# Half of the last queries ahead of the values of pair 63, and expert 1 in the banks of the scores with its bias products behind its third tile

## The chip, the core and the metric

The kernel runs on one core of a Trainium2 chip. Its five engines work side by side, each through its own list of instructions, and wait for one another by semaphores: TensorE (PE: products, and PEld, the load of the operand that stays), VectorE (DVE), ScalarE (ACT), GpSimd (POOL) and SyncE (SP), which here issues all DMAs. The metric is the device time of one execution in microseconds (us), as the median of several runs.

## The reference, cut to what matters

One layer of a perceiver: 8 batches of 64 queries of width 512 attend to 1601 context tokens of width 384 with 16 heads of 32 (a softmax attention), then come a linear attention among the 64 rows of each batch, and a mixture of 8 experts of which each row takes the best two.

```python
x = x + xattn(layernorm(x), ctx)      # q,k,v; softmax(q k^T / sqrt(32)) v; Wo, bo
x = x + attn(layernorm(x))            # Q,K = elu(.)+1; (Q KV) / (Q sum K); Wo, bo
inputs = layernorm(x)
logits = einsum('bsd,ed->bse', inputs, Wg)
topw, sel = top_k(logits, 2)          # softmax over the two
cw = sum(one_hot(sel, 8) * softmax(topw)[..., None], axis=-2)
y = einsum('bsd,eod->bseo', inputs, We) + be
x = x + einsum('bseo,bse->bso', y, cw)
```

All products that decide accuracy are made of 16-bit halves: a value is split into a high and a low part, and a product of two values is three products of parts (`split_mm`).

## The kernel before

The 512 rows are 4 tiles (`TT`) of 128. The softmax attention runs as 64 pairs of heads, 8 (`NP`) for each batch. For a pair TensorE makes the scores of all tokens in four banks of its result memory (`banks[:, 0:4]`, the banks of the scores), VectorE takes their maxima and subtracts them, ScalarE makes the exponentials and their high half, GpSimd the low half (`pair_low`), and TensorE then makes the values of the pair (`pair_values`, L1112). The other four banks are a ring in which projections, and in the last batch the first steps of the second attention, go round (`FINAL`, `plan_of`): they fill TensorE's time while a pair waits for the other engines. Jobs take the ring's banks in turn, and a job starts when the one four places ahead has been emptied (`ring_free`). Counted from 1, the last batch holds pairs 57 to 64; in the step of pair 63 the job `("q2", 0)` makes half of the second attention's queries for the first 256 rows, in the step of pair 64 the job `("q2", 1)` the other half. Each has two column blocks of 12 products (`queries`). The last pair's values go in two parts (`PARTS`), each behind its own low part (`last_lows`, L1409).

Behind the last pair (`tail_tensor`) come the transposes of the attention's last rows, the first key-value products `kv`, the output projection, the second attention, its projection, the third norm, and the experts. An expert's tile (`zt_by`) is 12 products of 128 rows, 128 columns and 512 moving columns. Its result goes to a bank, and VectorE adds it to `xs` with the row's weight for this expert (`add_expert`, semaphore `acc_ok`). Weights come in by DMA, ScalarE makes their high half (L685), VectorE the low half (`weight_lo`, L426), and there are two slots for experts, `e_slots`.

The order around the change: TensorE makes expert 0 in banks 4 to 7 (`ODD`), with the gate's logits (bank 0) in between; VectorE computes the gate's weights from the logits (`gating`, weights `cw`). Then TensorE transposes the weights of the four tiles to 8 rows (L623), ScalarE copies them (L679, `cwt`), and TensorE makes the four bias products, weights by the 8 rows of `be`, in banks 0 to 3 (L629). Expert 1 follows in banks 4 to 7, each tile behind VectorE's sum of the bias product of that tile, and the loop over experts 2 to 7 follows that, in the low and the high banks in turn. In every expert's tile TensorE waits until `acc_ok` has a count that frees the bank.

SyncE issues the DMAs in one order. The load of the weights number 1 (`stage_weight`) takes the rows of `be` and `wg` along; the next in its list is `stack_keys`, 12 DMAs that put a chunk of keys where TensorE reads them.

## Time and profile before

| | us |
|---|---|
| median of 3 runs | 736.92 (734.93 to 737.14) |
| the profiled execution, its own time | 738.43 |
| its span, first to last instruction | 736.2 |
| TensorE busy | 706.7 (96%) |
| VectorE busy | 547.6 (74%) |
| ScalarE busy | 478.2 (65%) |
| GpSimd busy | 316.8 (43%) |
| mean granted TensorE clock | 0.988 |

Times in the rows below are microseconds from the span's start. A group of instructions shows its start, its length, engine, line and operation, what it writes and reads with shapes, and in brackets how long its engine was idle before it and what ended that. Records of products overlap: a product of 512 columns is 0.38 us long in the records, but the next starts 0.22 after it. The granted clock is the share of TensorE's full speed that the chip gave it, 1.00 or 0.50. A single-precision product is two records. The last batch fills the span from about 510, the experts from 639 to its end.

### The profile page before, as it was taken

What the parts mean: (1) busy time and instruction counts of PE and PEld (TensorE: products, weight loads), DVE (VectorE), ACT (ScalarE), POOL (GpSimd) and SP (SyncE); (2) the same over time, 40 slices, a digit from 0 to 9 for tenths busy, and PEclk for the clock granted to TensorE, in tenths of its full rate; (3) what the DMA queues carried; (4) which work ended last, traced back from release to release, by engine and by line L of the source; (5) the groups of instructions that cost most, each with busy time, mean ns of one, the idle gap of its engine ahead of it and who ended that gap; (6) DMA issues with size and microseconds to landing.
All of it is one profiled execution on the core that took longest, in us unless ns stands there. A gap on an engine that the chain in (4) does not pass through costs nothing.

```text
span 736.2 us, 17976 instructions
## 1 busy us (share of the span) xinstructions
PE 706.7 (96%) x7468; PEld 533.4 (72%) x7468; DVE 547.6 (74%) x898; ACT 478.2 (65%) x729; POOL 316.8 (43%) x119
## 2 busy tenths in 40 slices
PE   3998999999999999999999999989998899999998
PEld 2586888888888888888888888878765657544443
DVE  6555878878787888878788877869888887764552
ACT  4536878877887897788789778868857733111220
POOL 2305634755773475367347536733324373100000
PEclk9999999999999999999999999999999999989999
DMA  8532363446236344723643473554443131002201
GB/s 324 160 73 69 78 212 91 114 93 214 70 77 208 86 106 89 222 69 75 179 121 83 91 220 74 131 133 127 126 126 82 49 107 53 24 8 106 101 13 57
DMA packets 40701, 81.70 MB, mean 111 GB/s; under 512 B 21544, under 2 KB 21672, under 8 KB 38832
## 3 DMA queue, kind: packets, MB, share of 16 engines
q1 hardware_dynamic: 40624, 80.61, 39.6%
q8 instruction: 57, 0.93, 0.6%
q14 instruction: 20, 0.16, 0.1%
HBM read 38.33 MB, written 1.05 MB: 53 GB/s over the span
## 4 chain that ended last, share of the span: by engine, by line
PE 86%; DVE 6%; ACT 2%; DMA 2%; POOL 1%; issue 1%; SPq 1%; POOLq 0%; ACTq 0%; DVEq 0%
PE banks L327 68%; PE banks L1112 6%; PE banks L1089 6%; PE banks L1127 2%; DVE probs L1392 2%; DVE tile_mx L1380 1%; DMA kv_mem<-in_wq 1%; PE banks L1097 1%; PE banks L1102 1%; PE banks L543 1%; ACT probs L1257 1%; DVE kv_mem L1373 1%; PE banks L629 1%; PE banks L463 1%; POOL wkv_lo L421 1%
## 5 line engine op out<-in xcount | busy, mean ns | idle before, releaser
L1024 POOL TENSOR_TENSOR pp<-probs,pp 124x1664 f16<-124x1664 f32 x63 | 210.7, 3345 | 269.1 <-ACT pp L1253 269.1
L327 PE MATMUL banks<-wkv_hi,ctx_hi 128*124 128x256 f16 (+1 forms) x624 | 172.5, 276 | 0.0
L327 PE MATMUL banks<-wkv_hi,ctx_lo 128*124 128x256 f16 (+1 forms) x624 | 170.9, 274 | 0.0
L327 PE MATMUL banks<-wkv_lo,ctx_hi 128*124 128x256 f16 (+1 forms) x624 | 170.8, 274 | 0.0
L1380 DVE TENSOR_REDUCE tile_mx<-banks 124x128 f32<-124x1664 f32 x64 | 121.0, 1890 | 47.5 <-PE banks L1089 47.5
L327 PE MATMUL banks<-ctx_hi,wkv_hi 128*128 128x403 f16 x384 | 129.5, 337 | 0.0
L327 PE MATMUL banks<-ctx_lo,wkv_hi 128*128 128x403 f16 x384 | 129.2, 336 | 0.0
L327 PE MATMUL banks<-ctx_hi,wkv_lo 128*128 128x403 f16 x384 | 129.1, 336 | 0.0
L1392 DVE TENSOR_TENSOR probs<-banks,mx_row 124x1664 f32<-124x1664 f32 x63 | 118.3, 1878 | 2.8 <-ACT mx_row L1244 2.2
L1257 ACT ACTIVATE probs<-probs 124x1664 f32<-124x1664 f32 x63 | 100.2, 1591 | 18.4 <-DVE probs L1392 18.2
L1253 ACT CAST pp<-probs 124x1664 f16<-124x1664 f32 x63 | 99.4, 1577 | 0.0
L327 PEld LDWEIGHTS banks<-wkv_hi,ctx_hi 128*124 128x124 f16 (+1 forms) x624 | 84.7, 136 | 4.9 <-DVE o_mem L1418 0.2
L327 PEld LDWEIGHTS banks<-wkv_lo,ctx_hi 128*124 128x124 f16 (+1 forms) x624 | 84.7, 136 | 2.3
L327 PEld LDWEIGHTS banks<-wkv_hi,ctx_lo 128*124 128x124 f16 (+1 forms) x624 | 84.6, 136 | 0.0
L1216 ACT CAST kv_mem<-banks 124x512 f16<-124x512 f32 (+2 forms) x128 | 63.5, 496 | 28.8 <-PE banks L327 28.1
L1373 DVE TENSOR_TENSOR kv_mem<-banks,kv_mem 124x512 f16<-124x512 f32 (+2 forms) x128 | 73.4, 574 | 11.0 <-ACT kv_mem L1216 10.8
L1014 POOL TENSOR_TENSOR ctx_lo<-ctx_raw,ctx_hi 128x1612 f16<-128x1612 f32 x23 | 74.9, 3257 | 3.2 <-ACT ctx_hi L1279 3.2
L1112 PE MATMUL banks<-kv_mem,pp 124*128 124x65 f16 x1638 | 60.8, 194 | 2.5 <-POOL pp L1024 2.5
L1089 PE MATMUL banks<-q,kv_mem 96*128 96x64 f16 x1664 | 59.0, 193 | 2.6 <-DMA kv_mem<-kst 2.1
L1112 PEld LDWEIGHTS banks<-kv_mem,pp 124*128 124x128 f16 x1638 | 58.7, 98 | 3.6 <-issue 2.7
L327 PEld LDWEIGHTS banks<-ctx_hi,wkv_lo 128*128 128x128 f16 x384 | 37.6, 98 | 28.9 <-issue 0.7
L1089 PEld LDWEIGHTS banks<-q,kv_mem 96*128 96x128 f16 x1664 | 53.2, 98 | 3.3 <-issue 2.2
(170 smaller groups left out, 1037.3 us busy)
## 6 DMA issues: line engine op xcount, KB each, us to landing
ctx_raw<-in_ctxt SPq DMA_DIRECT2D x24, 806.0 KB, 6.5
kv_mem<-kst SPq DMA_DIRECT2D x192, 100.8 KB, 2.2
kv_mem<-zt_hi SPq DMA_DIRECT2D x128, 100.8 KB, 2.2
ctx_raw<-in_we SPq DMA_DIRECT2D x8, 1024.0 KB, 4.8
kv_mem<-zt_lo SPq DMA_DIRECT2D x64, 100.8 KB, 2.2
q<-q_all SPq DMA_DIRECT2D x96, 16.0 KB, 1.9
xs<-in_x SPq DMA_DIRECT2D x4, 256.0 KB, 3.9
kv_mem<-in_wq SPq DMA_DIRECT2D x1, 1024.0 KB, 8.5
```

The source lines that it names most:

```text
L327: mm = nc.tensor.matmul(dst, (lh, ll)[a], (rh, rl)[b], start=first and i == 0, stop=last and i == n - 1)
L1014: nc.gpsimd.tensor_tensor(ctx_lo[:, par, k, :], raw[:, k, :], ctx_hi[:, par, k, :], ALU.subtract).then_inc(ctx_lo_ok, 1)
L1024: nc.gpsimd.tensor_tensor(p_lo, pair_of(n), p_hi, ALU.subtract).then_inc(p_lo_ok, 1)
L1089: mm = nc.tensor.matmul(st[:, t * P + 64 * s:t * P + 64 * s + 64], k3[0:96, 4 * (q % 2) + 2 * (g % 2) + s, t * TK:t * TK + P], q3[0:96, b ...
L1112: mm = nc.tensor.matmul(head_of(bank, s), src[0:w, 2 * t + s].rearrange("p a q -> p (a q)"), vx[0:w, t, g, VH * s:VH * s + 2 * HD + 1], st ...
L1127: mm = nc.tensor.matmul(scores[:, c, :], w_mem[:, a, k, c * P:(c + 1) * P], (zt_hi, zt_lo)[b][:, k, :], start=first and i == 0, stop=last ...
L1216: return nc.scalar.copy(v_hi[0:m, t0:t0 + nt, 8 * hf:8 * hf + 8, :], ring[0:m, bank, 0:nt * 256].rearrange("p (t g f) -> p t g f", t=nt, g=8))
L1253: nc.scalar.copy(p_hi, pair_of(n)).then_inc(p_hi_ok, 1)
L1257: nc.scalar.activation(pair_of(n), pair_of(n), ACT.Exp, scale=SCALE / (WS * WS)).then_inc(exp_ok, 1)
L1373: return nc.vector.tensor_tensor(v_lo[0:m, t0:t0 + nt, 8 * hf:8 * hf + 8, :], ring[0:m, bank, 0:nt * 256].rearrange("p (t g f) -> p t g f" ...
L1380: nc.vector.tensor_reduce(tile_mx[0:TK, :], st[0:TK].rearrange("p (t q) -> p q t", t=NT), AX.X, ALU.max).then_inc(tile_mx_ok, 1)
L1392: nc.vector.tensor_tensor(probs2[0:TK, n % 2].rearrange("p (t q) -> p t q", t=NT), st[0:TK].rearrange("p (t q) -> p t q", t=NT), mx_row[0: ...
```

## The change

1. In the last batch the first column block of `("q2", 1)`, 12 products, is made before the values of pair 63, in the bank that the job will take. The job itself then makes only the second block.
2. Expert 1 goes to banks 0 to 3, behind expert 0 without the gate's products in between: tiles 2 and 3 first, then one transpose, then tile 0, then the bias products, then tile 1. Bank 1 is the last, because only there the result stands behind the bias sums.
3. The gate's weights are written into `cwp`, 128 columns that are cleared first, with tile t's 8 weights at column 32t. One transpose puts them at rows 32t, so each bias product reads 8 rows that lie in another group of 32 rows of the array. `be` is loaded four times, to those rows. The products go to banks 4 to 7.
4. VectorE makes the low half of expert 2's weights ahead of expert 1's sums, adds tiles 2, 3 and 0, then the four bias products, then tile 1. Counts in the waits follow that order, and the loop's waits get stricter ones.

```diff
--- before.py
+++ after.py
@@ -150,7 +150,7 @@
 
         ot_hi, ot_lo = (q_all[:, i].rearrange("p (h s) t -> p h s t", h=2) for i in range(2))
         rowb = sb("rowb", [P, 2, D])
-        be_sb = ctx_raw[0:E, 2 * KD * D:2 * KD * D + D]
+        be_sb = ctx_raw[:, 2 * KD * D:2 * KD * D + D]
         behind = 2 * KD * D + D
         wg_raw = ctx_raw[:, behind:behind + KD * E].rearrange("p (k e) -> p k e", k=KD)
         wg_hl = ctx_raw[:, behind + KD * E:behind + 2 * KD * E].bitcast(F16).rearrange("p (h k e) -> p h k e", h=2, k=KD)
@@ -158,7 +158,8 @@
         bo2_row = late(D)
         m8 = late(TT * 8).rearrange("p (t e) -> p t e", t=TT)
         gate = late(8 * TT).rearrange("p (i t) -> p i t", i=8)
-        cwt = late(TT * P)[0:E].rearrange("e (t p) -> e t p", t=TT)
+        cwp = late(P).rearrange("p (t e) -> p t e", t=TT)
+        cwt = late(P)
         bqk = sb("bqk", [P, 2, KD])
         braw = sb("braw", [P, 3, KD])
         bvr = sb("bvr", [P, 2, 2])
@@ -371,7 +372,8 @@
             src = (wop, wk2, wv2, wq2, wo2)[w] if w < NW else we[w - NW]
             sp.dma_start(stages[w % 2], src).then_inc(st_in[w % 2], 16)
             if w == 1:
-                sp.dma_start(be_sb, be).then_inc(be_in, 16)
+                for t in range(TT):
+                    sp.dma_start(be_sb[32 * t:32 * t + E, :], be).then_inc(be_in, 16)
                 sp.dma_start(wg_raw, wg).then_inc(wg_in, 16)
 
 
@@ -482,10 +484,10 @@
                             [(w_slots[0][0][:, 2 * a + b, :], w_slots[0][1][:, 2 * a + b, :]) for a, b in order],
                             hf != 1, hf != 0)
 
-        def queries(tp, i, bank, between=None):
+        def queries(tp, i, bank, between=None, columns=(0, 1)):
 
             s = slice(tp * 256, tp * 256 + 256)
-            for c in (2 * i, 2 * i + 1):
+            for c in (2 * i + j for j in columns):
                 mm = split_mm(bank[:, (c % 2) * 256:(c % 2) * 256 + 256],
                               [(w_slots[3][0][:, k, c * P:(c + 1) * P], w_slots[3][1][:, k, c * P:(c + 1) * P]) for k in range(KD)],
                               [(zt_hi[:, k, s], zt_lo[:, k, s]) for k in range(KD)], between=between if c % 2 else None, at=6)
@@ -508,7 +510,7 @@
                 return rows_to_zt(i, dst, phi_k)
             if kind == "q2":
                 pe.wait_ge(lo2_ok, 4)
-                return queries(0, i, dst, between)
+                return queries(0, i, dst, between, (1,) if i else (0, 1))
             pe.wait_ge(lo2_ok, 2 if kind == "kk" else 3)
             pe.wait_ge(ring_free, after_final(("zt", i)))
             return zt_by(w_slots[1 if kind == "kk" else 2], i, dst, between)
@@ -618,24 +620,30 @@
                          [(wg_hl[:, 0, k, :], wg_hl[:, 1, k, :]) for k in range(KD)]).then_inc(lg_full, 1)
             first_expert(2)
             first_expert(3)
+
+            def second_expert(t):
+                zt_by(e_slots[1], t, banks[:, t, :]).then_inc(moe_full, 1)
+
+            pe.wait_ge(lo2_ok, NW + 2)
+            second_expert(2)
+            second_expert(3)
             pe.wait_ge(cw_ok, 1)
+            pe.wait_ge(acc_ok, 1)
+            nc.tensor.transpose(banks[:, ODD, 0:P], cwp.rearrange("p t e -> p (t e)"), ident).then_inc(cwt_full, 1)
+            second_expert(0)
+            pe.wait_ge(be_in, 16 * TT)
+            pe.wait_ge(cwt_ok, 1)
+            pe.wait_ge(acc_ok, TT)
             for t in range(TT):
-                mm = nc.tensor.transpose(banks[0:E, 1, t * P:(t + 1) * P], lg[:, 15, t, :], ident)
-            mm.then_inc(cwt_full, 1)
-            pe.wait_ge(be_in, 16)
-            pe.wait_ge(lo2_ok, NW + 2)
-            pe.wait_ge(cwt_ok, 1)
-            for t in range(TT):
-                nc.tensor.matmul(banks[:, t, :], cwt[:, t, :], be_sb, start=True, stop=True).then_inc(be_full, 1)
-            for t in range(TT):
-                pe.wait_ge(acc_ok, TT + t + 1)
-                zt_by(e_slots[1], t, banks[:, ODD + t, :]).then_inc(moe_full, 1)
+                e = slice(32 * t, 32 * t + E)
+                nc.tensor.matmul(banks[:, ODD + t, :], cwt[e, :], be_sb[e, :], start=True, stop=True).then_inc(be_full, 1)
+            second_expert(1)
             with pe.Fori(1, E // 2) as j:
                 for p in range(2):
                     pe.wait_ge(lo2_ok, j * 2 + (NW + 1 + p))
                     for t in range(TT):
 
-                        pe.wait_ge(acc_ok, j * 8 + (4 * p + t + 1))
+                        pe.wait_ge(acc_ok, j * 8 + (4 * p + (1, 4, 3, 4)[t]))
                         zt_by(e_slots[p], t, banks[:, 4 * p + t, :]).then_inc(moe_full, 1)
 
         def ot_high(bg, hf, bank):
@@ -676,7 +684,7 @@
             act.wait_ge(d_ok, 1)
             nc.scalar.activation(gate[:, 3, :], gate[:, 2, :], ACT.Exp).then_inc(e_ok, 1)
             act.wait_ge(cwt_full, 1)
-            nc.scalar.copy(cwt, banks[0:E, 1, :].rearrange("e (t p) -> e t p", t=TT)).then_inc(cwt_ok, 1)
+            nc.scalar.copy(cwt, banks[:, ODD, 0:P]).then_inc(cwt_ok, 1)
             with act.Fori(0, (E - 2) // 2) as j:
                 for p in range(2):
                     act.wait_ge(moe_full, j * 8 + (4 * p + 4))
@@ -874,20 +882,28 @@
                 dve.wait_ge(moe_full, t + 1)
                 nc.vector.scalar_tensor_tensor(xs[:, t, :], banks[:, ODD + t, :], lg[:, 14, t, 0:1], xs[:, t, :],
                                                ALU.mult, ALU.add).then_inc(acc_ok, 1)
+            weight_lo(dve, NW + 2, NW + 3)
+
+            def add_second(n, t):
+                dve.wait_ge(moe_full, TT + n + 1)
+                dve.wait_ge(acc_ok, TT if n < 3 else 3 * TT - 1)
+                nc.vector.scalar_tensor_tensor(xs[:, t, :], banks[:, t, :], lg[:, 14, t, 1:2], xs[:, t, :],
+                                               ALU.mult, ALU.add).then_inc(acc_ok, 1)
+
+            for n, t in enumerate((2, 3, 0)):
+                add_second(n, t)
             for t in range(TT):
                 dve.wait_ge(be_full, t + 1)
-                dve.wait_ge(acc_ok, t + 1)
-                nc.vector.tensor_tensor(xs[:, t, :], banks[:, t, :], xs[:, t, :], ALU.add).then_inc(acc_ok, 1)
+                dve.wait_ge(acc_ok, 2 * TT - 1)
+                nc.vector.tensor_tensor(xs[:, t, :], banks[:, ODD + t, :], xs[:, t, :], ALU.add).then_inc(acc_ok, 1)
+            add_second(3, 1)
 
             def add_expert(e, bank, t):
                 dve.wait_ge(moe_full, e * TT + (t + 1))
-                dve.wait_ge(acc_ok, e * TT + (t + 1))
+                dve.wait_ge(acc_ok, e * TT + TT)
                 nc.vector.scalar_tensor_tensor(xs[:, t, :], banks[:, bank + t, :], lg[:, 14, t, bass.ds(e, 1)], xs[:, t, :],
                                                ALU.mult, ALU.add).then_inc(acc_ok, 1)
 
-            weight_lo(dve, NW + 2, NW + 3)
-            for t in range(TT):
-                add_expert(1, ODD, t)
             weight_lo(dve, NW + 3, NW + 4)
             with dve.Fori(1, E // 2 - 1) as j:
                 for p in range(2):
@@ -911,9 +927,10 @@
                 return a.unsqueeze(2).to_broadcast([P, TT, E])
 
             L, eq, key, one1, l2, eq2, key2, one2, c1, c2 = (lg[:, i, :, :] for i in range(10))
-            cw, cws = lg[:, 15, :, :], lg[:, 14, :, :]
+            cw, cws = cwp[:, :, 0:E], lg[:, 14, :, :]
             first, second, delta, ex, den, w1, w2 = (gate[:, i, :] for i in range(7))
             revs = rev.unsqueeze(1).to_broadcast([P, TT, E])
+            step(nc.vector.memset(cwp, 0.0))
             dve.wait_ge(lg_full, TT)
             step(nc.vector.tensor_scalar(L, banks[:, 0, 0:TT * E].rearrange("p (t e) -> p t e", t=TT), 1.0 / WS, None, ALU.mult))
             for t in range(TT):
@@ -1179,6 +1196,9 @@
                         if final and job[0] == "pv" and 3 <= g < NP - 2:
                             pe.wait_ge(diff_ok, i * NP + (g + 2))
                             pair_scores(pe, i, g + 2)
+                        if final and job == ("pv", NP - 2):
+                            pe.wait_ge(ring_free, n0 + (n + 1 - RING + 1))
+                            queries(0, 1, ring[:, (n + 1) % RING, :], columns=(0,))
                         pe.wait_ge(ring_free, n0 + (n - RING + 1))
                         if job[0] == "pv" and final and g == NP - 1:
                             mm = pair_values(job[1], ring[:, n % RING, :], pe)
```

What stands where, by engine. TensorE at pair 63 (line 1112, now 1129, with `pp`: values of pair 63; without: of pair 64; zt by ctx_lo: the last queries). Before:

```order
L1102 MATMUL banks<-cst,mx 128x128 [waits mx_ok]
L1112 MATMUL banks<-kv_mem,pp 128x65 [waits p_lo_ok,p_hi_ok,ring_free]
L1112 MATMUL banks<-kv_mem,pp 128x65 x25
L327 MATMUL banks<-zt_hi,ctx_lo 128x256 [waits lo2_ok,ring_free]
...
L1112 MATMUL banks<-kv_mem 128x65 [waits last_lo,ring_free]
L1112 MATMUL banks<-kv_mem 128x65 x13
L1112 MATMUL banks<-kv_mem 128x65 [waits last_lo]
```

Now:

```order
L1119 MATMUL banks<-cst,mx 128x128 [waits mx_ok]
L328 MATMUL banks<-zt_hi,ctx_lo 128x256 [waits ring_free]
...
L1129 MATMUL banks<-kv_mem,pp 128x65 [waits p_lo_ok,p_hi_ok,ring_free]
L1129 MATMUL banks<-kv_mem,pp 128x65 x25
L328 MATMUL banks<-zt_hi,ctx_lo 128x256 [waits lo2_ok,ring_free]
...
L1129 MATMUL banks<-kv_mem 128x65 [waits last_lo,ring_free]
L1129 MATMUL banks<-kv_mem 128x65 x13
L1129 MATMUL banks<-kv_mem 128x65 [waits last_lo]
```

Twelve query products moved from behind the values of pair 63 to ahead of them; the ring's wait moved along.

TensorE from expert 0 (weights in ctx_hi) to expert 2 (again ctx_hi; expert 1 is in ctx_lo). Before:

```order
L327 MATMUL banks<-ctx_hi,zt_hi 128x512 [waits zt_ok]
...
L623 MATMUL banks<-cst,kv_mem 8x128 [waits cw_ok]
L623 MATMUL banks<-cst,kv_mem 8x128 x3
L629 MATMUL banks<-ctx_raw,kv_mem 128x512 [waits cwt_ok,lo2_ok,be_in]
L629 MATMUL banks<-ctx_raw,kv_mem 128x512 x3
L327 MATMUL banks<-ctx_lo,zt_hi 128x512 [waits acc_ok]
...
L638 ISA [waits lo2_ok]
```

Now:

```order
L328 MATMUL banks<-ctx_hi,zt_hi 128x512 [waits zt_ok]
...
L328 MATMUL banks<-ctx_lo,zt_hi 128x512 [waits lo2_ok]
...
L632 MATMUL banks<-cst,kv_mem 128x128 [waits acc_ok,cw_ok]
L328 MATMUL banks<-ctx_lo,zt_hi 128x512 x2
...
L639 MATMUL banks<-ctx_raw,kv_mem 128x512 [waits acc_ok,cwt_ok,be_in]
L639 MATMUL banks<-ctx_raw,kv_mem 128x512 x3
...
L646 ISA [waits lo2_ok]
L328 MATMUL banks<-ctx_hi,zt_hi 128x512 [waits acc_ok]
```

Two tiles of expert 1 stand ahead of the transpose, one between it and the bias products, one behind these.

VectorE behind expert 0's sums (banks with kv_mem: sums with a weight; without: bias sums; lines 426 and 428: low halves of experts 2 and 3). Before:

```order
L875 SCALAR_TENSOR_TENSOR xs<-banks,kv_mem,xs 128x512 [waits moe_full] x3
L880 TENSOR_TENSOR xs<-banks,xs 128x512 [waits acc_ok,be_full] x4
L426 SCALAR_TENSOR_TENSOR ctx_hi<-ctx_raw,ctx_hi 128x2048 [waits hi2_ok]
L885 SCALAR_TENSOR_TENSOR xs<-banks,kv_mem,xs 128x512 [waits acc_ok,moe_full] x4
L426 SCALAR_TENSOR_TENSOR ctx_lo<-ctx_raw,ctx_lo 128x2048 [waits hi2_ok]
```

Now:

```order
L883 SCALAR_TENSOR_TENSOR xs<-banks,kv_mem,xs 128x512 [waits moe_full] x3
L428 SCALAR_TENSOR_TENSOR ctx_hi<-ctx_raw,ctx_hi 128x2048 [waits hi2_ok]
L890 SCALAR_TENSOR_TENSOR xs<-banks,kv_mem,xs 128x512 [waits acc_ok,moe_full] x3
L898 TENSOR_TENSOR xs<-banks,xs 128x512 [waits acc_ok,be_full] x4
L890 SCALAR_TENSOR_TENSOR xs<-banks,kv_mem,xs 128x512 [waits acc_ok,moe_full]
L428 SCALAR_TENSOR_TENSOR ctx_lo<-ctx_raw,ctx_lo 128x2048 [waits hi2_ok]
```

The bias sums moved behind the low half of expert 2 and three of expert 1's sums.

## Rows read from the trace of the kernel before

**Rows 1.** Busy time by stretch, PE: stretch, length, busy (records), granted clock, DMA.

```profile
488.50:490.60 2.10, 0.00 (x1) 1.00 0.91 215
491.90:495.20 3.30, 3.30 (x17) 0.50 0.03 6
578.50:580.50 2.00, 0.01 (x1) 1.00 0.00 0
580.60:583.90 3.30, 2.93 (x34) 0.50 0.01 2
584.00:588.50 4.50, 3.81 (x52) 1.00 0.01 4
655.70:662.40 6.70, 6.70 (x14) 0.50 0.15 23
```

**Rows 2.** Chain that ended last, its end: start, us, engine, line, records.

```profile
653.15 4.69 PE banks L629 x8
657.84 75.10 PE banks L327 x336
```

**Rows 3.** Timeline of PE, expert 1: start, us, engine, line, out<-in, records.

```profile
651.80 0.60 PE L623 MATMUL banks<-cst,kv_mem 128*8 128x128 f32 x4
...
670.47 0.59 PE L327 MATMUL banks<-ctx_hi,zt_hi 128*128 128x512 f16 x2
```

**Rows 4.** Timeline of DVE, 650 to 675.

```profile
650.91 2.73 DVE L875 SCALAR_TENSOR_TENSOR xs<-banks,kv_mem,xs 128x512 f32<-128x512 f32 x4
654.28 0.69 DVE L880 TENSOR_TENSOR xs<-banks,xs 128x512 f32<-128x512 f32 x1 [0.65 <-PE banks L629]
655.14 0.69 DVE L880 TENSOR_TENSOR xs<-banks,xs 128x512 f32<-128x512 f32 x1 [0.17 <-PE banks L629]
...
672.70 2.29 DVE L426 SCALAR_TENSOR_TENSOR ctx_lo<-ctx_raw,ctx_lo 128x2048 f16<-128x2048 f32 x1 [1.27 <-ACT ctx_lo L685]
```

**Rows 5.** Timeline of ACT: a 128x128 copy, and an expert's high half.

```profile
554.91 0.27 ACT L1244 COPY mx_row<-banks 128x128 f32<-128x128 f32 x1 [2.29 <-PE banks L1102]
555.07 0.61 ACT L1212 ACTIVATE kst<-banks,bqk 128x403 f16<-128x403 f32 x1
...
670.75 1.91 ACT L685 ACTIVATE ctx_lo<-ctx_raw 128x2048 f16<-128x2048 f32 x1 [15.93 <-PE banks L327]
```

**Rows 6.** Timelines around pair 63: PE, then DVE, then ACT.

```profile
578.23 0.27 PE L1102 MATMUL banks<-cst,mx 128*128 128x128 f32 x1
580.97 1.59 PE L1112 MATMUL banks<-kv_mem,pp 124*128 124x65 f16 x26 [2.46 <-POOL pp L1024]
...
585.66 0.27 PE L327 MATMUL banks<-zt_hi,ctx_lo 128*128 128x256 f16 x1
585.77 0.95 PE L1112 MATMUL banks<-kv_mem 124*128 124x65 f16 x26
...
588.51 1.06 PE L474 MATMUL banks<-cst,o_all 128*128 128x128 f32 x8 [0.70 <-ACT o_all L1231]
...
577.98 0.68 DVE L712 SCALAR_TENSOR_TENSOR ctx_lo<-banks,rowb 128x512 f32<-128x512 f32 x1
...
583.53 0.96 DVE L1409 TENSOR_TENSOR kv_mem<-probs,kv_mem 124x768 f16<-124x768 f32 x1 [0.51 <-ACT kv_mem L1265]
...
585.97 0.88 DVE L707 TENSOR_SCALAR kv_mem<-banks,braw 128x256 f32<-128x256 f32 x2
...
586.76 0.21 ACT L1223 COPY o_mem<-banks 64x66 f32<-64x66 f32 x1
```

**Rows 7.** Timeline of SP, be to the keys; PE behind the keys.

```profile
482.43 0.38 SPq L374 DMA_DIRECT2D ctx_raw<-in_be  x1
482.86 0.37 SPq L375 DMA_DIRECT2D ctx_raw<-in_wg  x1
483.34 7.55 SPq L361 DMA_DIRECT2D kv_mem<-kst  x12
...
490.60 0.92 PE L1089 MATMUL banks<-q,kv_mem 96*128 96x64 f16 x26 [2.15 <-DMA kv_mem<-kst]
```

## The prediction

> **What bounds the kernel now.** I read the clock by stretch first. TensorE's granted clock is 1.00 nearly everywhere and falls to 0.50 (1.2 instead of 2.4 GHz) in places; three concern this change [rows 1]: at 491.9, after 2.10 us without a product; at 580.6, after 2.00 us and more without one; and at 655.7, in the middle of the four bias products, which feed 8 of the array's 128 rows. Next the chain that ended last: its two last pieces of length are the bias products, 4.69 us, and the experts behind them, 75.10 us in which TensorE waits for nothing [rows 2]. So from 651.80 on TensorE sets the end.
>
> There the timeline shows what the change is after [rows 3]: the gate's transposes start at 651.80, expert 2 at 670.47. These 18.67 us hold four tiles of expert 1. A tile at full speed takes (657.84 + 75.10 - 670.47) / 24 = 2.60 us (24 tiles of six experts), so 10.4 us are work and 8.3 are not: the transposes, the wait for ScalarE's copy, 4.6 us of bias products, and some 2.3 us because expert 1's first products run at 0.50 until about 662.4 [rows 1].
>
> **The end: expert 1.** After the change the products of its tiles 2 and 3 follow expert 0 directly: banks 2 and 3 were emptied before the gate's logits were made, and expert 1's low half is GpSimd's, split ahead of the last norms. They run 651.80 to 657.00, cover the gating's tail, and make room for one transpose instead of four, which ends near 657.3. ScalarE's copy lies under tile 0 (657.1 to 659.7); so the old wait goes.
>
> The four bias products then stand at 659.75. At the full clock one takes 0.86 us (the second result was added 0.86 after the first [rows 4]), so 3.43 one after the other; wholly side by side, 0.86. Each is two records of 0.43 (8 records for 4). If a row group's second record goes along with the next group's first, it is 5 x 0.43 = 2.1 us. No row shows products of different row groups standing alternately, so 0.86 to 3.43 is the bound, and I take 2.1. By the Trainium skill ("TensorE: Matmul & The Clock Gate", Part 3: Packing small matmuls) four products on four row groups ran 3.07 times as fast as one after the other. That would make an estimate of 1.1 us, inside the bound; no run here shows it. With tile 1 behind, TensorE is ready for expert 2 at 663.2, 664.5 or 665.8.
>
> But VectorE is late next. Its order puts the low half of expert 2's weights ahead of expert 1's sums, and that waits for ScalarE, which now gets to it only after the later copy. Copy at 657.30; the next operation starts 0.16 after a 128x128 copy [rows 5]: 657.47. The high half takes 1.91 [rows 5], and VectorE starts 0.04 after its end [rows 4, 5]: 659.4. Low half 2.29, three sums at 2.73 / 4 = 0.68 each, two bias sums at 0.69 less what overlaps [rows 4]: 665.1. Expert 2's first tile waits for exactly this second bias sum (the count 9 is 4 of expert 0, 3 of expert 1, 2 of the bias), with 0.1 for the wake-up 665.2. So expert 2 starts at 665.2, whichever way the bias products overlap, at 665.9 if they don't. Its tile 1 waits for all 12 sums, three further ones of about 0.7, done near 667.1, before it is due at 667.8. Behind that the loop's stricter counts ask for sums that end more than a microsecond before their tile. The gain is 670.47 - 665.2 = 5.3 us, bounds -1.0 (fourth rival) and 5.5.
>
> The clearing of cwp, 128x128, stands before VectorE's wait for the logits and costs nothing; without that cover it would lengthen the gating, whose weights TensorE asks for only behind two more tiles, so it would cost nothing either.
>
> **The half queries before pair 63.** TensorE waits 2.46 us for GpSimd's low half before the values of pair 63 [rows 6]. Twelve products of 0.11 (585.66 to 585.77 [rows 6]) are 1.31 us. They need the bank that VectorE empties at 577.98 + 0.68 = 578.66, so they run about 578.75 to 580.1 and fit before 580.97. With the clock kept up, the last values' inputs then are what is late: VectorE's second low part, 583.53 + 0.96 = 584.49, against 585.77 now. But behind those values nothing waits for TensorE: VectorE is at work until the second queries' columns (585.97 + 0.88), which could start 0.15 earlier at most, and ScalarE's copy of the last rows (586.76) stands behind its own scaling of pair 63. The transposes at 588.51 come perhaps 0.05 earlier. Gain 0.05, bounds -0.1 and 0.2.
>
> The idle time isn't gone, it is spread: about 1.0 us before the second part of the last values, 0.9 before the first products of keys and values (they wait for pair 63's sums, just ahead of 585.97), 1.6 before the transposes. That is 3.5 us in the 5 from 583.5 to 588.5, where TensorE now rests 0.7 [rows 1]. After rests of 2.0 and 2.1 the clock was at 0.50 each time, so I expect the fall here, ahead of work that bounds. The Trainium skill ("TensorE: Matmul & The Clock Gate", the table under Why this matters for your kernels) warns of just that: idle gaps between bursts bring back the slow clock. The trace agrees, 0.50 after each of the two long rests; by that rule a fall moves from where it was free to the transposes. Price: eight transposes at half speed bring ScalarE's first copy 0.43 late (4 x 0.11, by eight in 1.06 [rows 6]) and the second 0.86 less the 0.4 it waits anyway: +0.5 us; bounds 0 and 2.1 (first rival).
>
> **The extra DMAs.** be now goes out four times, and SyncE is not free there: be, wg and the next keys follow each other without a pause, 0.43 for the issue of be [rows 7]. Three more move the keys by 1.29 us, and TensorE already waits 2.15 for them at 490.60 [rows 7]. What is in front of them is the load of a whole weight, wk, and the DMA engines are at 0.91 in that wait [rows 1], so most of the delay is spent in a queue that was there already: +0.2, bounds 0 and 1.3.
>
> **Sum.** -5.3 - 0.05 + 0.5 + 0.2 = -4.65 against the profiled execution's 738.43 (span 736.2 and 2.2 around it): 733.8. That execution was 1.51 above the median of 736.92 (734.93 to 737.14), less than one fall of the clock on the path costs; the same sum on the median gives 732.3.
>
> **Rivals.**
> First: the clock stays low until the output projection. Then the four key-value products also double, 1.0 us more in front of the projection, and its first 3 us lose a half (a fall near 587 and 6.7 us of low clock, as behind 655.7, end near 594, 3 us after the projection starts): +2.1 in place of 0.5, 733.9. For it: after 655.7 the clock stayed low for 6.7 us, though TensorE was busy all the while [rows 1]. Against it: at 580.6 to 583.9 the work at half speed was enough to lift it [rows 1].
> Second: the keys come the full 1.29 late: 733.4. For it: the keys follow each other at SyncE's pace. Against it: the busy DMA engines.
> Third: the bias products run one after the other and the clock falls in them as now. Expert 2 starts at 659.75 + 3.43 + 2.60 + 2.3 = 668.1 and the gain is 2.4: 735.2. For it: the fall at 655.7 came in just these products. Against it: then they stood behind a pause.
> Fourth, on the other side: the fall comes as the first bias product starts, all four take 1.71 (0.86 doubled), 6.8 us, and tile 1 loses its 2.3 behind them. Expert 2 starts at 659.75 + 6.8 + 2.6 + 2.3 = 671.5, 1.0 later than now: 738.6. It decides only if the products neither overlap nor start at the full clock; dense tiles right in front speak against it.
> That the half queries don't fit (a bank emptied after 579.6 instead of 578.66) would delay pair 63 by the excess, and there is slack of 0.9 us.
>
> **How the numbers follow.** Forecast 0.50 (732.3, own range 730.8 to 733.0), first rival 0.20, second 0.08, third 0.17, fourth 0.05. The range 730.8 to 735.2 takes in the first two rivals and half of the third. About 0.3%, 2.2 us, is what a measurement of this kernel can tell from no change: faster by more is below 734.7. That holds for the forecast, the first and second rival and a fifth of the third, 0.80. The rest is within 0.3%, 0.16, but for the fourth with a late key or a longer fall on top, 0.04.
>
> **What would show it.** Right: expert 2 starts about 5.3 us nearer to 651.80, TensorE idle up to a microsecond before it with VectorE's bias sum as releaser, the clock at 1.00 from 651 on; the values of pair 63 at full speed but the transposes no earlier. Wrong: records of the bias products 3.4 us long in sum, a clock of 0.50 behind 659, a wait for the keys longer than 2.5 us, or a rest before the transposes after which the clock is still 1.00.

## The result and the profile after

| | before | after |
|---|---|---|
| median, us (20 runs each) | 736.46 (731.31 to 739.12) | 733.89 (729.34 to 736.06) |
| ratio after / before | | 0.9969, interval 0.9954 to 0.9983 |
| the profiled execution: its time, span | 738.43, 736.2 | 729.34, 727.1 |
| mean granted clock | 0.988 | 0.993 |

The change gains 0.31%, 2.3 us (1.3 to 3.4). I had forecast 4.65, so the gain is half of it. The time, 733.89, lies inside the range of 730.8 to 735.2, but outside the forecast's own (730.8 to 733.0), and within a tenth of a microsecond of the first rival's 733.9.

The profiled execution of the changed kernel is the lowest of its 20, 9.1 us below that of the kernel before. Most of this is not the change: pair 63's values start 6.63 us earlier (580.97 [rows 6], now 574.34), behind work that the change leaves alone but for three small DMAs. By the timelines of TensorE 2.9 us of it stand before the first scores, 1.7 near 60 and 2.1 near 490; at these two places the clock fell in the kernel before and not in this execution. So I read the two stretches that the change touches each from its own start.

**Expert 1.** Timeline of TensorE in the changed kernel, expert 1 to expert 2; it answers to [rows 3].

```profile
647.95 0.59 PE L328 MATMUL banks<-ctx_lo,zt_hi 128*128 128x512 f16 x2
...
653.14 0.27 PE L632 MATMUL banks<-cst,kv_mem 128*128 128x128 f32 x1
...
655.93 1.14 PE L639 MATMUL banks<-ctx_raw,kv_mem 8*128 8x512 f32 x8
...
661.35 0.61 PE L328 MATMUL banks<-ctx_hi,zt_hi 128*128 128x512 f16 x2 [1.58 <-DVE xs L898]
```

Expert 1 follows expert 0 at 647.95 and expert 2 starts at 661.35: 13.40 us, where the gate's transposes stood 18.67 ahead of expert 2. Gain 5.27. The four bias products take 1.14 in the records (4.69 before [rows 2]). TensorE then rests 1.58 us, and VectorE ends that rest. Timelines of VectorE and, below, of ScalarE in the same stretch [rows 4, 5]:

```profile
655.63 2.29 DVE L428 SCALAR_TENSOR_TENSOR ctx_hi<-ctx_raw,ctx_hi 128x2048 f16<-128x2048 f32 x1 [5.78 <-ACT ctx_hi L693]
657.84 2.06 DVE L890 SCALAR_TENSOR_TENSOR xs<-banks,kv_mem,xs 128x512 f32<-128x512 f32 x3
660.01 2.48 DVE L898 TENSOR_TENSOR xs<-banks,xs 128x512 f32<-128x512 f32 x4
```

```profile
653.45 0.27 ACT L687 COPY kv_mem<-banks 128x128 f32<-128x128 f32 x1 [9.40 <-PE banks L632]
653.69 1.91 ACT L693 ACTIVATE ctx_hi<-ctx_raw 128x2048 f16<-128x2048 f32 x1
```

The chain is the predicted one: copy, high half, low half, three sums, two bias sums, expert 2. From expert 2 on the experts take 62.48 (end of the chain that ended last):

```profile
661.35 62.48 PE banks L328 x288
```

**Pair 63 to the second attention.** Timeline of TensorE [rows 6]; L476 are the transposes that stood at 588.51 before, the L328 here the output projection, L465 the transposes of keys and values behind it.

```profile
574.34 0.95 PE L1129 MATMUL banks<-kv_mem,pp 124*128 124x65 f16 x26 [0.77 <-POOL pp L1041]
...
577.92 0.54 PE L1129 MATMUL banks<-kv_mem 124*128 124x65 f16 x12 [0.80 <-DVE kv_mem L1429]
579.24 1.16 PE L528 MATMUL banks<-ctx_lo,o_all 64*128 64x129 f32 x8 [0.78 <-DVE o_mem L1438]
581.83 1.94 PE L476 MATMUL banks<-cst,o_all 128*128 128x128 f32 x8 [1.44 <-ACT o_all L1251]
583.70 2.09 PE L528 MATMUL banks<-ctx_lo,o_all 64*128 64x129 f32 x8
585.72 6.76 PE L328 MATMUL banks<-w_mem,q_all 128*128 128x512 f16 x24
...
594.85 0.66 PE L465 MATMUL banks<-cst,kv_mem 128*128 128x128 f32 x4 [0.73 <-DVE kv_mem L312]
```

The wait of 2.46 is 0.77 and the values of pair 63 take 0.95 instead of 1.59. Behind them stand rests of 0.80, 0.78 and 1.44, and then everything on the path is slow: the transposes 1.94 (1.06 before), L528 2.09 (1.16 at full clock just above), the projection 6.76 (5.35 before). By stretch [rows 1]:

```profile
576.90:581.70 4.80, 1.91 (x28) 1.00 0.01 3
581.90:588.50 6.60, 6.60 (x23) 0.50 0.12 38
588.70:594.80 6.10, 5.42 (x34) 1.00 0.48 156
651.00:661.30 10.30, 8.78 (x44) 1.00 0.22 64
```

TensorE at work for 1.91 of 4.80 us, then 6.6 us at 0.50, though it is busy all the while. The last row is the expert stage, where the clock holds. From pair 63's first product to L465 it is 594.85 - 574.34 = 20.51 us; in the kernel before 17.74 (580.97 to 598.71). So 2.77 of the 5.27 are given back, and 2.50 is left, about what all the runs show (2.3).

### The profile page after: what moved, and what is told of

It is laid out like the page before. It is cut to its first block, busy times and chain, and to the rows that moved or that the text cites. A ratio compares the mean times of both kernels' runs of the same rounds, so it can differ in the third digit from the quotient of the medians.

```text
span 727.1 us, 17966 instructions
## 1 busy us (share of the span) xinstructions
PE 699.1 (96%) x7465; PEld 529.8 (73%) x7465; DVE 547.2 (75%) x899; ACT 477.9 (66%) x729; POOL 317.3 (44%) x119
## 4 chain that ended last, share of the span: by engine, by line
PE 86%; DVE 7%; ACT 3%; issue 2%; SPq 1%; DMA 1%; POOL 0%; ACTq 0%; DVEq 0%; POOLq 0%
PE banks L328 67%; PE banks L1129 6%; PE banks L1106 6%; PE banks L1144 2%; DVE tile_mx L1400 1%; DVE probs L1412 1%; PE banks L1114 1%; PE banks L1119 1%; PE banks L545 1%; PE banks L528 1%; DVE kv_mem L1393 1%; ACT probs L1277 1%; PE banks L465 1%; DMA bvr<-in_bvp 0%; PE banks L1139 0%
## 5 line engine op out<-in xcount | busy, mean ns | idle before, releaser
L328 PE MATMUL banks<-wkv_hi,ctx_hi 128*124 128x256 f16 (+1 forms) x624 | 171.8, 275 | 0.0
L328 PE MATMUL banks<-wkv_hi,ctx_lo 128*124 128x256 f16 (+1 forms) x624 | 170.1, 273 | 0.0
L328 PE MATMUL banks<-wkv_lo,ctx_hi 128*124 128x256 f16 (+1 forms) x624 | 170.1, 273 | 0.0
L328 PE MATMUL banks<-ctx_hi,wkv_hi 128*128 128x403 f16 x384 | 128.6, 335 | 0.0
L328 PE MATMUL banks<-ctx_hi,wkv_lo 128*128 128x403 f16 x384 | 128.4, 334 | 0.0
L328 PE MATMUL banks<-ctx_lo,wkv_hi 128*128 128x403 f16 x384 | 128.4, 334 | 0.0
L328 PEld LDWEIGHTS banks<-wkv_hi,ctx_hi 128*124 128x124 f16 (+1 forms) x624 | 84.2, 135 | 4.8 <-DVE o_mem L1438 0.2
L328 PEld LDWEIGHTS banks<-wkv_lo,ctx_hi 128*124 128x124 f16 (+1 forms) x624 | 84.2, 135 | 2.3
L328 PEld LDWEIGHTS banks<-wkv_hi,ctx_lo 128*124 128x124 f16 (+1 forms) x624 | 84.1, 135 | 0.0
L328 PEld LDWEIGHTS banks<-ctx_hi,wkv_lo 128*128 128x128 f16 x384 | 37.4, 97 | 28.5
```

What stands on the lines that cost most here:

```text
L328: mm = nc.tensor.matmul(dst, (lh, ll)[a], (rh, rl)[b], start=first and i == 0, stop=last and i == n - 1)
```

## The experiments

Theory FALL: the half queries free nothing and spread the rest, so the clock falls ahead of work that bounds. Rivals: KEYS, the extra loads of `be` hold the keys up; PHASE, the missing part has to do neither with the half queries nor with the keys, because the expert stage gains less in most executions than in the profiled one; ORDER, the new order around pair 63 costs or gains by itself. One table first, worked out from the timelines of TensorE: A is pair 63's first product to the transposes of keys and values (both kernels' pair starts when GpSimd's low half is done), with the stretch in which the clock was at 0.50; B is expert 1's first product (in the kernel before the gate's transposes) to expert 2's.

| kernel | ratio to before, interval | A, us | clock low | B, us |
|---|---|---|---|---|
| before | 1 | 17.74 | 580.6 to 583.9 | 18.67 |
| after | 0.9969 (0.9954 to 0.9983) | 20.51 | 581.8 to 588.6 | 13.40 |
| e1_half_queries | 1.0040 (1.0012 to 1.0069) | 21.47 | 583.0 to 593.4 | 18.68 |
| e2_expert1 | 0.9951 (0.9929 to 0.9973) | 18.92 | 587.5 to 591.4 | 13.4 |
| e3_be_late | 0.9975 (0.9951 to 0.9999) | 21.15 | 582.5 to 593.5 | 13.4 |
| e4_filled | 0.9951 (0.9927 to 0.9975) | 17.68 | none | 13.4 |
| e5_sums_first | 0.9962 (0.9941 to 0.9983) | 21.23 | 584.0 to 594.5 | 12.10 |
| e6_old_order_filled | 0.9939 (0.9913 to 0.9964) | 20.60 | 577.9 to 581.2 | 12.1 |
| e7_filled_sums | 0.9896 (0.9860 to 0.9933) | 17.68 | none | 12.1 |
| e8_half_filled | 0.9978 (0.9954 to 1.0002) | 17.69 | none | 18.67 |
| e9_old_order_filled2 | 0.9897 (0.9874 to 0.9921) | 17.68 | none | 12.09 |
| e10_filled_sums_again | 0.9888 (0.9863 to 0.9912) | 17.68 | none | 12.10 |
| e11_one_group | 0.9985 (0.9965 to 1.0005) | 21.59 | 586.0 to 596.0 | 14.22 |

**The half queries alone, on the kernel before.**

```diff
+                        if final and job == ("pv", NP - 2):
+                            pe.wait_ge(ring_free, n0 + (n + 1 - RING + 1))
+                            queries(0, 1, ring[:, (n + 1) % RING, :], columns=(0,))
...
-                return queries(0, i, dst, between)
+                return queries(0, i, dst, between, (1,) if i else (0, 1))
```

> Only the half queries are moved ahead of the values of pair 63; expert 1 and the bias products stay as before. Theory FALL (the rests now stand ahead of the transposes, and TensorE's clock falls there): slower than before by 2 to 3 us, ratio 1.003 to 1.004; the first transposes of the last rows come within 0.1 us of where they stood, counted from the values of pair 63, and the granted clock is 0.50 in them and into the projection. Rival KEYS (what is missing of the gain is lost to the four loads of be ahead of the keys) and rival PHASE (the expert stage gains less in most executions than in the profiled one): no change here, ratio 1.000, clock 1.00 in the transposes or a fall that costs under 0.5 us.

739.12 us against 735.38, 2.9 us slower by the ratio, and the interval leaves out 1, the forecast of KEYS and PHASE. Clock by stretch, and the timeline of TensorE:

```profile
580.00:582.90 2.90, 1.32 (x22) 1.00 0.02 6
583.00:593.40 10.40, 8.96 (x32) 0.51 0.09 25
```

```profile
584.82 1.94 PE L474 MATMUL banks<-cst,o_all 128*128 128x128 f32 x8 [1.44 <-ACT o_all L1234]
...
588.71 7.72 PE L327 MATMUL banks<-w_mem,q_all 128*128 128x512 f16 x24
```

This part of the change, alone, is a loss; the low clock lasts to 593.4, 4.7 us into the projection (5.35 in the kernel before, 7.72 here).

**Expert 1 alone.** The changed kernel without the lines above.

> The changed kernel with the half queries put back behind the values of pair 63. FALL: the expert stage keeps its 5.3 us and nothing is given back, ratio 0.993 to 0.994 (4.5 to 5.3 us faster than before), clock 1.00 in the transposes. KEYS and PHASE: as the changed kernel, ratio about 0.997 (2.3 us faster).

731.46 us, ratio 0.9951, a gain of 3.6, where FALL said 0.993 to 0.994, KEYS and PHASE 0.997. The interval takes in both, so the ratio alone doesn't decide. The trace shows why the gain is less than FALL's: in this order too a fall came, later and shorter, behind the transposes and in the projection:

```profile
578.70:586.20 7.50, 5.52 (x84) 1.00 0.01 3
587.50:591.40 3.90, 3.90 (x15) 0.56 0.04 14
```

```profile
587.25 1.72 PE L528 MATMUL banks<-ctx_lo,o_all 64*128 64x129 f32 x8
588.90 6.41 PE L328 MATMUL banks<-w_mem,q_all 128*128 128x512 f16 x24
```

A is 18.92, so 1.2 of the 5.27 goes, and 4.1 is left. The old order doesn't protect the clock either: in the kernel before the low stretch (580.6 to 583.9) left A within 0.06 us of its value at full clock, here it lies on the path. B speaks against PHASE: it is 13.4 in each of the four traces with the changed kernel's expert stage, and 18.67 or 18.68 in each of the three with that of before.

**The loads of `be` late.** Four DMAs moved from ahead of the keys to behind the last pair's rows:

```diff
-                for t in range(TT):
-                    sp.dma_start(be_sb[32 * t:32 * t + E, :], be).then_inc(be_in, 16)
                 sp.dma_start(wg_raw, wg).then_inc(wg_in, 16)
...
             sp.dma_start(bo2_row, bo2.to_broadcast([P, D])).then_inc(last_row_in, 16)
+            for t in range(TT):
+                sp.dma_start(be_sb[32 * t:32 * t + E, :], be).then_inc(be_in, 16)
```

> The changed kernel with the four loads of be issued behind the last pair, where SyncE has nothing else to do, so none stands ahead of the keys. FALL: as the changed kernel, ratio about 0.997, and TensorE's wait for the keys (1.70 us in the changed kernel, 2.15 before) is at most 0.3 us shorter. KEYS: the wait is 1.3 us or more shorter and the ratio 0.994 to 0.995. PHASE: 0.997.

0.9975, as the changed kernel, where KEYS said 0.994 to 0.995. TensorE's wait for the keys, in the changed kernel and here, and the issue of `be` in the changed kernel (SyncE):

```profile
477.55 1.39 SPq L376 DMA_DIRECT2D ctx_raw<-in_be  x4
...
485.63 0.92 PE L1106 MATMUL banks<-q,kv_mem 96*128 96x64 f16 x26 [1.70 <-DMA kv_mem<-kst]
```

```profile
488.82 0.92 PE L1106 MATMUL banks<-q,kv_mem 96*128 96x64 f16 x26 [1.66 <-DMA kv_mem<-kst]
```

1.70 with all four loads ahead, 1.66 with none, where KEYS wanted a difference of 1.3: KEYS falls as the cause of the missing 2 us. That the three more loads cost nothing isn't shown: with one load ahead the wait was 1.68 to 2.15 in three traces, with four 1.70 to 2.60 in nine, 2.29 or more in seven of these. A few tenths are not excluded.

**Idle products in the rests.** 3 products ahead of the second part of pair 64's values, 3 ahead of `kv(0)` and 6 behind it, into a bank that nobody reads then; the rest is the changed kernel (`idle_products(n)` is n of the products written out below it). In e8_half_filled the same on top of e1_half_queries.

```diff
+                    if t:
+                        idle_products(3)
                     last_pe.wait_ge(last_lo, PARTS.index(t) + 1)
...
+            for _ in range(3):
+                nc.tensor.matmul(banks[:, 2, :], zt_hi[:, 0, 0:P], w_slots[3][0][:, 0, :], start=True, stop=True)
             pe.wait_ge(ring_free, N0_LAST + n_final - 2)
             kv(0)
+            for _ in range(6):
+                nc.tensor.matmul(banks[:, 2, :], zt_hi[:, 0, 0:P], w_slots[3][0][:, 0, :], start=True, stop=True)
```

> The changed kernel with products whose result nobody reads put into TensorE's rests: 3 ahead of the second part of the last values, 3 ahead of the first key-value products and 6 behind them (12 x 0.22 us, into an empty bank). FALL: the clock is 1.00 in the transposes and the 2 to 3 us come back, ratio 0.993 to 0.994. KEYS and PHASE: as the changed kernel, 0.997, or worse by the products' length.

> The kernel before with the half of the last queries moved ahead (e1_half_queries, 1.004 against the kernel before) and with the same 3, 3 and 6 idle products in the rests; expert 1 as before. Theory FALL: what the move costs is the low clock alone, so the ratio comes back to 0.999 to 1.001, the clock is 1.00 in the transposes and the projection, and the stretch from pair 63's first product to the transposes of keys and values is 17.7 us (before 17.74, e1_half_queries 21.47). Rival ORDER (the order itself costs 3 us, as the second half of the pair now stands behind more work): 1.004 still, and 20 us or more.

e4_filled: 730.84 us, 0.9951; the interval takes in FALL's 0.993 to 0.994 and the rivals' 0.997, so the traces decide. Clock and TensorE's timeline:

```profile
576.20:583.70 7.50, 7.17 (x85) 1.00 0.01 3
583.70:593.80 10.10, 9.14 (x56) 1.00 0.17 37
```

```profile
583.70 1.06 PE L476 MATMUL banks<-cst,o_all 128*128 128x128 f32 x8
584.69 1.16 PE L528 MATMUL banks<-ctx_lo,o_all 64*128 64x129 f32 x8
586.16 5.35 PE L328 MATMUL banks<-w_mem,q_all 128*128 128x512 f16 x24 [0.32 <-DVE q_all L703]
```

Every product on the path is back at its full speed, and A is 17.68, 0.06 below the kernel before. It isn't the profiled execution alone: the mean granted clock of its 12 executions was 0.993 to 0.998 (median 0.995), in those of e3_be_late, where the rests stay empty, 0.985 to 0.995 (median 0.987). e8_half_filled came to 0.9978 with A at 17.69: the 2.9 us that the move had cost are gone, and its interval and that of e1_half_queries don't touch. By A the clock accounts for all of it; ORDER's 20 us and 1.004 did not come.

**The sums ahead of the split.** The text below words the edit wrongly, its numbers stand: what moves is VectorE's low half of expert 2 (2.29 us), from ahead of expert 1's sums to behind the first two of them.

```diff
-            weight_lo(dve, NW + 2, NW + 3)
...
             for n, t in enumerate((2, 3, 0)):
+                if n == 2:
+                    weight_lo(dve, NW + 2, NW + 3)
                 add_second(n, t)
```

> The changed kernel, with VectorE's three weighted additions of expert 0 (2.06 us, first output tile group) moved behind the two sums of expert 1 with its bias on tiles 2 and 3. In the changed kernel TensorE stands 1.58 us ahead of expert 2 until those sums have emptied the banks. Theory SUMS (the rest is VectorE's order alone): the rest falls to 0.2 us or less, the stretch from expert 1's first product to expert 2's from 13.40 to about 12.0 us, and the time by 1.4 us, a ratio to the kernel before of 0.9955 to 0.996 where the changed kernel had 0.9969 to 0.9975. Rival OTHER (something else is due as late, the next bank's reader or the split of expert 2's weights): the rest stays above 1 us, ratio 0.997.

0.9962, B 12.10. TensorE's rest ahead of expert 2 and VectorE's order:

```profile
664.89 0.60 PE L328 MATMUL banks<-ctx_hi,zt_hi 128*128 128x512 f16 x2 [0.27 <-DVE xs L898]
```

```profile
655.59 0.75 DVE L888 SCALAR_TENSOR_TENSOR xs<-banks,kv_mem,xs 128x512 f32<-128x512 f32 x1 [0.89 <-PE banks L328]
658.18 0.75 DVE L888 SCALAR_TENSOR_TENSOR xs<-banks,kv_mem,xs 128x512 f32<-128x512 f32 x1 [1.84 <-PE banks L328]
660.48 2.29 DVE L428 SCALAR_TENSOR_TENSOR ctx_hi<-ctx_raw,ctx_hi 128x2048 f16<-128x2048 f32 x1 [1.55 <-ACT ctx_hi L693]
```

Two sums now run while VectorE would wait for ScalarE. The rest is 0.27 (1.58), where SUMS said 0.2 or less and OTHER above 1: a gain of 1.30 in the trace. The interval of the ratio is too wide to show it alone.

**Both, in either order around pair 63.** e7_filled_sums and e10_filled_sums_again are one kernel: fill and sums first. The two others have the old order of the queries, with the idle products in its rests.

> The changed kernel, its order kept, with the sums first (e5_sums_first) and 3, 3 and 6 idle products in TensorE's rests around pair 63 (e4_filled, which had 0.9951 against the kernel before). Theories FALL and SUMS: both gains add up, 0.9951 - 0.0019 = 0.993, about 730 us where the kernel before has 735.4, and no fall of the clock from pair 63 to the output projection. If the sums are worth nothing: 0.995. If the clock falls elsewhere in its place: 0.995 and a low clock in another stretch.

> The changed kernel with the old order around pair 63 (all last queries behind the pair's first part), with the sums first as in e5_sums_first, and with TensorE's three rests there (2.46, 0.52 and 1.44 us) filled with 9, 2 and 6 idle products whose result nobody reads. Theory FALL (the clock is all that the order around pair 63 decides): the clock is 1.00 from pair 63 to the end of the projection and the ratio is that of e7_filled_sums to within 0.001, about 0.993. Rival ORDER (the earlier half of the queries is itself worth 1.7 us, hidden so far by the clock): this kernel is 0.0023 above e7_filled_sums, about 0.9955.

> As e6_old_order_filled, but with the 9 idle products where they belong, in the rest of 2.46 us ahead of the values of pair 63 (in e6_old_order_filled they stood ahead of the values of pair 64 and delayed these by 2 us). Old order around pair 63, 2 and 6 idle products in the two later rests, sums first. Theory FALL: the clock is 1.00 from pair 63's values to the end of the projection, the stretch from pair 63's first product to the transposes of keys and values is 17.7 us as in e4_filled and e7_filled_sums (17.68), and the ratio is within 0.002 of that of e10_filled_sums_again, since the earlier queries save nothing by themselves. Rival ORDER (the earlier queries are worth 1.7 us once the clock holds): 19.4 us, and 0.0023 above e10_filled_sums_again.

> The kernel of e7_filled_sums once more, for more runs beside the others of this call: 0.9896 there from five runs. Theories FALL and SUMS give 0.993, e7_filled_sums alone 0.9896; I expect 0.990 to 0.993. If the two gains did not add up: 0.995.

e6_old_order_filled (0.9939, interval 0.9913 to 0.9964) decides nothing: my 9 products stood ahead of pair 64's values and held these up by 2 us, and the rest of 2.47 stayed empty:

```profile
578.28 1.59 PE L1139 MATMUL banks<-kv_mem,pp 124*128 124x65 f16 x26 [2.47 <-POOL pp L1045]
```

Mended in e9_old_order_filled2 it gave 0.9897 beside 0.9888 of the new order, 729.31 and 729.37 us, and A was 17.68 in both. Their first products and L465:

```profile
581.30 0.95 PE L1137 MATMUL banks<-kv_mem,pp 124*128 124x65 f16 x26 [0.53 <-POOL pp L1045]
...
598.98 0.66 PE L465 MATMUL banks<-cst,kv_mem 128*128 128x128 f32 x4 [0.73 <-DVE kv_mem L312]
```

```profile
578.61 0.95 PE L1139 MATMUL banks<-kv_mem,pp 124*128 124x65 f16 x26 [0.77 <-POOL pp L1045]
...
596.29 0.66 PE L465 MATMUL banks<-cst,kv_mem 128*128 128x128 f32 x4 [0.73 <-DVE kv_mem L312]
```

At full clock the move of the half queries is worth nothing, neither way. Both kernels beat the changed one: 7 to 8 us below the kernel before, with intervals that end below its interval. By A and B their gain is 0.06 + 6.57 = 6.6 us, 0.991, which both intervals take in. FALL and SUMS had added up ratios to 0.993; e7_filled_sums (0.9896) still takes that in, e10_filled_sums_again (0.9888, up to 0.9912) doesn't. In e9_old_order_filled2 the 9 products of e6_old_order_filled that stood ahead of pair 64's values are left out, and 9 stand ahead of pair 63's values:

```diff
+                        if final and job == ("pv", NP - 2):
+                            for _ in range(9):
+                                nc.tensor.matmul(ring[:, n % RING, :], zt_hi[:, 0, 0:P], w_slots[3][0][:, 0, :], start=True, stop=True)
```

**The bias products on one row group.**

All four products read the first 8 rows, so tiles 1 to 3 get tile 0's bias, and their own is left out; number and shape of the products stay.

```diff
-                e = slice(32 * t, 32 * t + E)
+                e = slice(0, E)
```

> The changed kernel, but each of the four bias products reads the first 8 rows (row group 0), so all of them take tile 0's weights and the bias of the other tiles is not the reference's; number and shape of the products are as they were. Theory GROUPS (the four row groups make them run side by side): one after the other they take 3.4 us in the records in place of 1.14, or up to 6.8 with the clock at 0.50; of the 2.3 us more, 1.6 go into TensorE's rest ahead of expert 2, so that expert 2 starts about 0.7 us later at the full clock, ratio 0.001 above the changed kernel (0.9969 to 0.9975), and 3 us or more later if the clock falls in them. Rival SHORT (the products are short for another reason than the groups): 1.1 us still, nothing changes.

```profile
662.22 3.70 PE L639 MATMUL banks<-ctx_raw,kv_mem 8*128 8x512 f32 x8
665.85 0.60 PE L328 MATMUL banks<-ctx_lo,zt_hi 128*128 128x512 f16 x2
...
668.45 0.59 PE L328 MATMUL banks<-ctx_hi,zt_hi 128*128 128x512 f16 x2
```

Clock in that stretch:

```profile
660.00:669.00 9.00, 9.00 (x34) 1.00 0.33 117
```

3.70 instead of 1.14, at a clock of 1.00. From the first bias product to tile 1 it is 3.63, in the changed kernel 1.08: 2.55 more. TensorE's rest ahead of expert 2 is gone, and B is 14.22, 0.82 more, where GROUPS said 0.7. The row groups do make the products run side by side, but two thirds of what that saves (1.73 of 2.55) are hidden in the rest that VectorE's order makes.

## Why the prediction was right, and where it was wrong

- **Expert 1**: 5.3 predicted, 5.27 measured. From ScalarE's copy to expert 2's start it took 7.9 as predicted (657.30 to 665.2; 653.45 to 661.35 measured), VectorE's bias sum was the last wait, and the clock held.
- **Bias products**: I took 2.1 between 0.86 and 3.43; they took 1.14, near the lower end, all four nearly side by side. Four on one group took 3.70, so packing is 3.2 times as fast. The 3.07 of the Trainium skill ("TensorE: Matmul & The Clock Gate", Part 3: Packing small matmuls) agrees, and the estimate of 1.1 from it was better than my 2.1. It changed nothing, as predicted, since VectorE's sums end the rest either way: that rest became 1.58, more than the microsecond I named.
- **Half queries**: -0.05 predicted, 0.00 (A, e9 against e10) to -0.06 (A, e4_filled against the kernel before) measured at full clock. Right.
- **The fall of the clock**: the mis-sized term, "+0.5 us; bounds 0 and 2.1"; it measured 2.77, outside these bounds. The place and the cause were right, the length was not. I let only the eight transposes run slowly, because the fall at 580.6 had lasted 3.3 us [rows 1]. It lasted 6.8 us in the changed kernel's trace and some 10 in the traces of e1, e3, e5 and e11, through L528 and into the projection. A grew by 2.77 to 3.85, and by ratio e1 lost 2.9. That is the first rival's mechanism, and its price of 2.1 was low too: it let the fall begin 1.5 us ahead of the transposes, but it began with them (581.8, 581.83), so all of it lay on work. Rows 1 held the length: 6.7 us behind 655.7, with TensorE busy throughout, as here. Two rows gave two lengths, and I took the shorter one for the forecast. By the Trainium skill ("TensorE: Matmul & The Clock Gate", the table under Why this matters for your kernels) idle gaps between bursts bring back the slow clock. The trace agrees in kind, with 0.50 behind the rests; but that row is about single gaps, longer than any of these, and here three of 0.80, 0.78 and 1.44 us, with 1.91 us of work in the 4.80, were enough.
- **Loads of `be`**: +0.2 predicted; 0.04 between the two traces compared (1.70 with, 1.66 without), with a spread over all traces that hides a few tenths. The issues were 0.35 each (1.39 / 4), not 0.43; that the queue in front took up the rest is argued, not shown.
- **Sum**: with the measured terms, -5.27 + 2.77 = -2.5 against -2.3 measured. The forecast's -4.65 was off by the one term. That the time came so near to the first rival's 733.9 is in part luck: the rival's gain was 3.0 from 736.92, and the 20 runs of the kernel before have a median of 736.46.

What stays open: why the low clock lasts 6.8 us in one execution and some 10 in others of the same order, and why falls elsewhere (near 60 and 490) come in some executions only. Near 60 TensorE rests 2.25 us for VectorE in the kernel before and in the changed one; the clock was 0.51 from 61.7 to 65.1 in the first and stayed at 1.00 in the second. No run here was made to settle it, and one trace doesn't show which rests are harmless.

## What to carry to other kernels

Filling a wait by moving work into it moves the wait; look where the rest reappears, add up the rests ahead of the next bounding work, and price a low clock by the longest fall in the trace as well as the shortest. Where nothing useful fits in a rest ahead of the critical path, idle products may be the cure: 12 of them bought back 2.8 us of the stretch by the trace (20.51 to 17.68). And when an engine's order is rewritten, put what frees a bank ahead of what waits for another engine.

## What the hardware showed that I had not expected

- The clock fell after three rests of 0.80, 0.78 and 1.44 us with 1.91 us of work among them (576.9 to 581.7); in the kernel before, two of the three falls in the rows followed single rests of 2.0 us and more, and the third came in the bias products, behind a rest of 0.76.
- It stayed at 0.50 for 6.6 us in which TensorE had no rest, across single-precision products with 64 rows and dense products of 128 rows.
- Single-precision products of 8 rows on four row groups cost 1.14 us for four, on one group 3.70: the four together cost little more than one of them there (3.70 / 4 = 0.93).
- Four small DMAs issued ahead of 12 urgent ones, behind a whole weight, left the wait for these at 1.70 us in one trace (1.66 with none of them ahead), but it was 2.29 or more in seven of nine traces with four, and at most 2.15 in the three with one.
